# The first 36 expert slots from a table of their own, laid among the last router batches, and the experts' second bias added by TensorE

## The chip, the core and the metric

The kernel runs on one core of a Trainium2 chip. The metric is the device time of one execution in microseconds (us). Before the change the median of three runs is 496.59 us (496.16 to 502.69).

## The reference, cut to what matters

The input is 32 sequences of 256 tokens with 128 features, 8192 tokens in all. First comes a gated linear attention block with 16 heads and a small feed-forward part. Then each token goes to a router that picks the best two of 8 experts and, of these, keeps the result of the higher-numbered one:

```
x = _layernorm(x + attention_block(x))                     # 8192 x 128
scores   = softmax(x @ gate_w + gate_b)                    # 8 experts
topk_s, topk_i = top_k(scores, 2)
dispatch = the two scores at their experts, 0 elsewhere
for i in range(8):
    wi = dispatch[:, i:i+1]
    h  = relu(x * wi @ w1[i] + b1[i])                      # 128 -> 512
    y  = h @ w2[i] + b2[i]                                 # 512 -> 128
    out = where(wi > 0, y, out)
x = _layernorm(x + out)
```

All of it is float32.

## The kernel before, in words

The kernel has three stages. Each engine has its own list of instructions, written out by hand in order; engines wait for each other on semaphores, and an engine that waits holds up all that stands behind it on its own list.

**Stage A** (16 pairs of sequences) is the attention block. **Stage B** goes over the same 16 items of 512 tokens, four tiles of 128 each: `first_product`, `gelu`, `second_product`, `rows_of` (adds on VectorE, DVE), `stats_of`, `transpose_rows` and `evacuate`, `logits`. The router then works on seven batches of items, `BATCHES = ((0, 2), (2, 5), (5, 8), (8, 11), (11, 13), (13, 15), (15, 16))`, that is 8, 12, 12, 12, 8, 8 and 4 tiles. For batch q, ScalarE (ACT) does `rstd(q)`, `exps(q)` and `norm_rows(q, ...)`, DVE does `logits_of`, `shift_of`, `choice_of` (19 small operations, each waiting for the one before) and `places_of`, and TensorE (PE) counts with `prefix(q)` (bf16 matmuls, L405 and L407). `places_of` gives each token its row in a DRAM area per expert (`expert_regions`). GpSimd (POOL) then stores each tile with one scatter (L573), 64 in all; scatter g of a batch waits until scatter g-2 of the batch has landed.

**Stage C** treats the experts' rows in 71 slots of 128 rows each (64 tiles, and up to 7 blocks that are not full). It begins with a table that DVE makes after the last `places_of` (L770 to L796): for each slot its expert and its first row. SyncE (SP) first writes a pad record behind each expert's last row (8 DMAs, L662), then loads the first 8 `slab`s (w1 and b1 of a slot's expert, 258 KB each, L651), then waits for all scatters, and then loads the records of each slot (L685, 65 KB) and further slabs. A slot goes through the engines in steps; in step k the engines work on different slots:

- ACT scales the rows of slot k-1 (L757); PE transposes slot k-2 (L714) and ACT copies the result (L737); PE multiplies slot k-3 with w1 (four matmuls, L708); ACT does bias and relu of half of it (L743), DVE the other half (L804); PE makes the y product of slot k-4 (four matmuls, L723) in one of two PSUM banks, `bank[6 + s]`; DVE adds the rows with the bias (L812), then takes mean and variance (L814, L817); ACT makes the reciprocal root (L750, L752), DVE the normed rows of slot k-5 (L823), and POOL scatters them to the output (L850).
- POOL also adds b2 of the slot's expert to the loaded rows: it copies the row numbers (L844) and writes `xb` (L845), which L812 reads.

Each f32 matmul shows as two records in the trace, so L708 and L723 have eight a slot, a transpose one.

Work around the change: `second_product(i)` on PE needs `rows_of(i - 1)`; PE's list ends with `second_product(15)`, `transpose_rows(15)`, `logits(15)`, `prefix(5)`, `prefix(6)`, and then stage C. ACT's list ends with `rstd(5)`, `exps(5)`, `norm_rows(5, 0, 4)`, `evacuate(15)`, `norm_rows(5, 4, 8)`, `rstd(6)`, `exps(6)`, `norm_rows(6, 0, 4)`, and stage C.

## Time and profile before

| | |
|---|---|
| median of three runs | 496.59 us |
| span of the profiled execution | 491.9 us |
| PE busy | 418.2 us (85%) |
| DVE busy | 365.8 us (74%) |
| ACT busy | 345.9 us (70%) |
| POOL busy | 346.4 us (70%) |
| mean granted TensorE clock | 0.926 of full speed |
| DMA | 62.42 MB, 127 GB/s mean |

The profile is of one execution; all times in it are in us from its start. A line names an engine and a line of the kernel (L708), what it writes and reads, and how many instructions are merged into it; in square brackets stands how long the engine was idle before and what ended that. [...]

### The profile page before, as it was taken

The numbers are of one execution on the slowest core, as the hardware profiler recorded it, in microseconds if no ns is written. First come the engines' busy times: TensorE is split into PE (matmuls) and PEld (weight loads), VectorE is DVE, ScalarE is ACT, GpSimd is POOL, SyncE is SP. The second block draws the span as 40 slices with busy tenths as digits, with TensorE's granted clock in tenths as the row PEclk, the third lists the DMA queues.
The fourth block names the chain that finished last, engine by engine and source line by source line (L and its number), as shares of the span: only waits on it lengthen the run. The fifth ranks groups of instructions, "written<-read, shape, count | busy, mean of one in ns | idle before, by whom it ended". The sixth has DMA issues, their size and how long they took to land.

```text
span 491.9 us, 10725 instructions
## 1 busy us (share of the span) xinstructions
PE 418.2 (85%) x2755; PEld 339.0 (69%) x2755; DVE 365.8 (74%) x1205; ACT 345.9 (70%) x981; POOL 346.4 (70%) x393
## 2 busy tenths in 40 slices
PE   5868999999999988999999895002999999999994
PEld 3326776666666665778877685001999999999994
DVE  4378999998898989447778766820577787778884
ACT  2639688888889878878896876101577777777773
...
DMA packets 44669, 62.42 MB, mean 127 GB/s; under 512 B 6703, under 2 KB 30130, under 8 KB 42561
## 3 DMA queue, kind: packets, MB, share of 16 engines
...
q8 instruction: 24, 0.39, 0.4%
q10 hardware_dynamic: 288, 0.34, 0.3%
q14 instruction: 37, 0.30, 0.2%
...
## 4 chain that ended last, share of the span: by engine, by line
PE 43%; POOL 24%; issue 16%; DMA 7%; DVE 6%; ACT 3%; POOLq 0%; SPq 0%; ACTq 0%; DVEq 0%
PE bank L723 14%; PE bank L708 13%; POOL states L1690 12%; PE bank L379 5%; DMA expert_regions<-row_buffers,row_i 4%; POOL slab L1696 4%; POOL row_buffers L1681 3%; PE bank L355 3%; POOL x_sb L1708 3%; POOL expert_regions L573 2%; PE bank L714 2%; PE bank L986 1%; PE bank L392 1%; DMA kv<-values_by_head 1%; PE bank L1011 1%
## 5 line engine op out<-in xcount | busy, mean ns | idle before, releaser
L850 POOL DMA_INDIRECT out_rows<-x_sb x71 | 71.0, 999 | 35.8 <-issue 25.8
L573 POOL DMA_INDIRECT expert_regions<-row_buffers,row_i x64 | 63.2, 988 | 45.9 <-DMA expert_regions<-row_buffers,row_i 18.3
L723 PE MATMUL bank<-ew,x_sb 128*128 x568 | 79.9, 284 | 0.1
L1690 POOL TENSOR_TENSOR states<-states,queries 128x1024 f32<-128x1024 f32 x32 | 74.9, 2362 | 5.7 <-DVE states L1527 5.7
L708 PE MATMUL bank<-x_sb,slab 128*128 128x128 f32 x568 | 77.0, 280 | 0.9 <-ACT x_sb L737 0.9
L1527 DVE TENSOR_TENSOR_SCAN states<-bank,kv 128x512 f32<-128x512 f32 x64 | 73.0, 1203 | 0.1
L708 PEld LDWEIGHTS bank<-x_sb,slab 128*128 128x128 f32 x568 | 70.7, 196 | 1.6 <-issue 1.6
L723 PEld LDWEIGHTS bank<-ew,x_sb 128*128 128x128 f32 x568 | 69.4, 193 | 2.5 <-issue 0.3
L986 PE MATMUL bank<-states,con 128*128 128x256 f32 x256 | 60.4, 381 | 0.4 <-DVE row_buffers L1543 0.4
L804 DVE TENSOR_SCALAR x_sb<-bank,slab 128x128 f32<-128x128 f32 x142 | 42.8, 343 | 22.9 <-PE bank L708 22.9
L986 PEld LDWEIGHTS bank<-states,con 128*128 128x128 f32 x256 | 47.5, 190 | 7.7 <-issue 1.9
L952 PE MATMUL bank<-ht,wc 128*64 128x256 f32 x320 | 45.4, 415 | 7.4 <-DVE kv L1518 5.2
L757 ACT ACTIVATE x_sb<-x_sb 128x128 f32<-128x128 f32 x71 | 27.5, 387 | 27.7 <-DMA x_sb<-expert_regions 27.7
L737 ACT ACTIVATE x_sb<-bank 128x128 f32<-128x128 f32 x71 | 19.7, 277 | 37.6 <-PE bank L714 37.6
L952 PEld LDWEIGHTS bank<-ht,wc 128*64 128x64 f32 x320 | 22.0, 144 | 34.4 <-issue 30.9
L743 ACT ACTIVATE x_sb<-bank,slab 128x128 f32<-128x128 f32 x142 | 43.9, 365 | 0.7 <-PE bank L708 0.6
L714 PE MATMUL bank<-con,x_sb 128*128 128x128 f32 x71 | 19.9, 281 | 26.4 <-ACT x_sb L757 26.4
L1518 DVE SCALAR_TENSOR_TENSOR kv<-bank,bias,kv 128x2048 f32<-128x2048 f32 x16 | 37.5, 2341 | 3.1 <-DMA kv<-values_by_head 3.1
L379 PE MATMUL bank<-w,kv 128*128 128x128 f32 x256 | 35.8, 300 | 3.1 <-ACT kv L420 2.6
L1011 PE MATMUL bank<-wo,row_buffers 128*128 128x256 f32 x128 | 31.6, 390 | 6.6 <-DVE row_buffers L1543 6.6
L379 PEld LDWEIGHTS bank<-w,kv 128*128 128x128 f32 x256 | 33.9, 213 | 4.6 <-ACT kv L420 3.2
L812 DVE TENSOR_TENSOR x_sb<-bank,x_sb 128x128 f32<-128x128 f32 x71 | 20.7, 292 | 18.9 <-PE bank L723 18.1
...
## 6 DMA issues: line engine op xcount, KB each, us to landing
...
out_rows<-x_sb POOLq DMA_INDIRECT x71, 3.6
expert_regions<-row_buffers,row_i POOLq DMA_INDIRECT x64, 2.3
...
```

The lines of the kernel that those rows point to most:

```text
L379: ins = pe.matmul(bank[7][:, g * P:(g + 1) * P], u_t[:, i % 2, m, g * P:(g + 1) * P], w2[:, m, :], start=(m == 0), stop=(m == 1))
L573: pool.indirect_dma_start(out=regions, out_offset=bass.IndirectOffsetOnAxis(ap=row_i[:, q, g:g + 1].bitcast(U32), axis=0), in_=rec[:, ring ...
L708: ins = pe.matmul(bank[2 + 2 * (c // 2) + s][:, (c % 2) * P:(c % 2 + 1) * P], slab[:, q, c * P:(c + 1) * P], c_xwt[:, s, :], start=True, s ...
L723: ins = pe.matmul(bank[6 + s][:, 0:D], c_ht[:, s, c * P:(c + 1) * P], ew2[:, bass.ds(e * HC + c * D, D)], start=(c == 0), stop=(c == HC - 1))
L743: ins = act.activation(c_ht[:, s, c * P:(c + 1) * P], bank[2 + s][:, c * P:(c + 1) * P], ACT.Relu, bias=slab[:, q, H + c:H + c + 1])
L804: ins = dve.tensor_scalar(c_ht[:, s, c * P:(c + 1) * P], bank[4 + s][:, (c - 2) * P:(c - 1) * P], slab[:, q, H + c:H + c + 1], 0.0, ALU.ad ...
L850: pool.indirect_dma_start(out=out, out_offset=bass.IndirectOffsetOnAxis(ap=c_id[:, q:q + 1].bitcast(U32), axis=0), in_=c_y[:, q, :], in_of ...
L952: ins = pe.matmul(to[b * KD:(b + 1) * KD, col:col + T], wc[:, w:w + KD], ht[:, i % 2, b * T:(b + 1) * T], start=True, stop=True)
L986: ins = pe.matmul(bank[4][:, w * T:(w + 1) * T], sel_v[:, v, :], states[:, i % 2, at:at + T], start=(v == 0), stop=(v == VL - 1))
L1518: dve.scalar_tensor_tensor(kv3, bank[1][:, 0:T].unsqueeze(1).to_broadcast([P, DV, T]), bias[:, B_K:B_K + 1], kv3, ALU.add, ALU.mult).then_ ...
L1527: ins = dve.tensor_tensor_scan(states[:, s, v * T:(v + 2) * T], bank[7][:, :], kv[:, s, v * T:(v + 2) * T], 0.0, ALU.mult, ALU.add)
L1690: pool.tensor_tensor(half, half, queries[:, s, :].unsqueeze(1).to_broadcast([P, VL, T]), ALU.mult).then_inc(q_applied, 1)
```

## The change

Slots 0 to 35 are taken from blocks that are already full when the first four batches (44 of 64 tiles) are placed: of 44 tiles at least 37 blocks are full. They get a table of their own, `slot_table(0)`, on DVE between `places_of(3)` and `rows_of(12)`; the table of the other 35, `slot_table(1)`, is made in three pieces between expert steps 9 to 11. The records of slots 0 to 35 are loaded once batches 0 to 3 are scattered; the pads are written at slot 20. The buffers of stage C now lie over `h2t`, not over `x_sb`, and the slabs are loaded once the gates are done with their place. The expert steps stand as `expert_step(k)` in the lists of PE, ACT and DVE among the last router operations (`choice_of(6)` in four parts), and POOL's output scatters (`store`) among the scatters of batches 5 and 6. `stats_of(15)` now comes before `places_of(5)`. There are 16 record buffers in place of 8.

L844, L845 and `xb` are gone. In their place `split_bias` (three DVE operations on 1024 elements, ahead of `choice_of(0)`) splits b2 into three bf16 parts, and PE adds them to each slot's y product with one more bf16 matmul (`three`, `bias_rows`). The y product has one bank (7) and not two, so each waits for the z-add of the slot before (`z_added`); the transpose has one bank (4).

```diff
+BATCHES = ((0, 2), (2, 5), (5, 8), (8, 11), (11, 13), (13, 15), (15, 16))
+EARLY_BATCHES = 4
+EARLY_TILES = 4 * BATCHES[EARLY_BATCHES - 1][1]
+EARLY = (EARLY_TILES - E + 1) // 4 * 4
+LATE = SLOTS - EARLY
...
-            def choice_of(q):
+            def choice_of(q, part=None):
...
+                if part in (None, 3):
+                    dve.wait_ge(picked_ready, q + 1)
...
+        RECORDS_C, SLABS_C, ACT_CHUNKS, PADS_AT = 16, 8, 2, 20
+        STEPS_C = SLOTS + 5
...
+            sp.wait_ge(o_scaled, PAIRS)
             sp.wait_ge(table_ready, 1)
...
+            for k in range(SLABS_C):
+                if k % 2 == 0:
+                    rows_and_firsts(k)
+                bring_slab(k)
+
+            sp.wait_ge(w1_done, 2 * over_items)
+            for q in range(EARLY_BATCHES):
                 all_scattered(sp, q)
+            for k in range(SLOTS):
+                if k == PADS_AT:
+                    pad_regions()
+                if k == EARLY:
+                    sp.wait_ge(table_ready, 2)
+                if k >= SLABS_C:
                     if k % 2 == 0:
                         rows_and_firsts(k)
+                    sp.wait_ge(relu_act, k - SLABS_C + 1)
+                    sp.wait_ge(relu_dve, k - SLABS_C + 1)
+                    bring_slab(k)
+                if k == EARLY:
+                    for q in range(EARLY_BATCHES, len(BATCHES)):
+                        all_scattered(sp, q)
+                    sp.wait_ge(padded, 16 * E)
+                    sp.wait_ge(pad_out, 16)
+                if k >= RECORDS_C:
+                    j = k - RECORDS_C
+                    sp.wait_ge(out_sc[j % 8], 16 * (j // 8 + 1))
+                bring_records(k)
...
+            def expert_step(k):
+                item, s = k - 3, (k - 3) % 2
+                if live(item):
+                    pe.wait_ge(slab_ld[item % SLABS_C], 16 * (item // SLABS_C + 1))
                     pe.wait_ge(xwt_evac, item + 1)
 
                     for c in range(HC):
+                        to = bank[2 + s] if c < ACT_CHUNKS else bank[s]
+                        at = (c if c < ACT_CHUNKS else c - ACT_CHUNKS) * P
+                        ins = pe.matmul(to[:, at:at + P], slab[:, item % SLABS_C, c * P:(c + 1) * P], c_xwt[:, s, :],
+                                        start=True, stop=True)
                     ins.then_inc(h_done, 1)
+                item, s = k - 2, (k - 2) % 2
+                if live(item):
                     pe.wait_ge(xw_done, item + 1)
+                    pe.transpose(bank[4][:, 0:P], c_xw[:, s, :], ident).then_inc(xwt_done, 1)
+                item, s = k - 4, (k - 4) % 2
+                if live(item):
                     e = expert(item)
 
                     pe.wait_ge(relu_act, item + 1)
                     pe.wait_ge(relu_dve, item + 1)
+                    need(pe, z_added, item)
                     for c in range(HC):
+                        pe.matmul(bank[7][:, 0:D], c_ht[:, s, c * P:(c + 1) * P],
+                                  ew2[:, bass.ds(e * HC + c * D, D)], start=(c == 0), stop=False)
+
+                    pe.matmul(bank[7][:, 0:D], three[:, :], bias_rows[:, bass.ds(e, D)], start=False,
+                              stop=True).then_inc(y2_done, 1)
                     if item % 4 == 3 and item + 1 < SLOTS:
                         expert(item + 1)
 
...
+            def split_bias():
+                c = bias_split
+                c.start(0)
+                dve.wait_ge(e_ld, 16 * len(expert_loads))
+                dve.wait_ge(eps_ready, 4)
+                c.link(dve.scalar_tensor_tensor(bias_left, eb2.bitcast(BF16)[:, 1::2], not_first[:, :], eb2, ALU.mult,
+                                                ALU.add))
                 c.join(dve)
+                c.link(dve.scalar_tensor_tensor(eb2, bias_left.bitcast(BF16)[:, 1::2], not_second[:, :], bias_left,
+                                                ALU.mult, ALU.add))
+                c.join(dve)
+                c.link(dve.tensor_copy(bias_rows[:, :], eb2.bitcast(BF16)[:, 1::2]))
+                c.end()
+            def slot_table(part, piece=None):
+                first, n, tiles_in = ((0, EARLY, EARLY_TILES), (EARLY, LATE, NTILE))[part]
+                c = dve_tab
+                def then(ins):
+                    c.link(ins)
+                    c.join(dve)
+                big = tab_big[:, 0:E * tiles_in].rearrange("p (e j) -> p e j", e=E)
+                ge = tab_ge[:, 0:n * E].rearrange("p (j e) -> p j e", e=E)
+                js = con[:, C_J:C_J + n]
+                if piece in (None, 0):
+                    c.start(part)
+                    then(dve.scalar_tensor_tensor(tab_cnt[:, :], next_row[:, :], 1.0 - P if part == 0 else 0.0,
+                                                  con[:, C_BASE:C_BASE + E], ALU.add, ALU.subtract))
+                    then(dve.tensor_tensor(big, tab_cnt[:, :].unsqueeze(2).to_broadcast([P, E, tiles_in]),
+                                           con[:, C_128:C_128 + tiles_in].unsqueeze(1).to_broadcast([P, E, tiles_in]),
+                                           ALU.is_gt))
+                    then(dve.tensor_reduce(tab_n[:, :], big, AX, ALU.add))
+                    if part == 1:
+                        dve.wait_ge(done_ready, 2)
+                    then(dve.tensor_tensor(tab_left[:, :], tab_n[:, :], tab_done[:, 0:E], ALU.subtract))
+                    then(dve.tensor_tensor(tab_skip[:, :], tab_n[:, :], tab_done[:, 1:E + 1], ALU.subtract))
+                if piece in (None, 1):
+                    then(dve.tensor_tensor_scan(tab_end[:, :], ones[:, 0:E], tab_left[:, :], 0.0, ALU.mult, ALU.add))
+                    then(dve.tensor_tensor(ge, js.unsqueeze(2).to_broadcast([P, n, E]),
+                                           tab_end[:, :].unsqueeze(1).to_broadcast([P, n, E]), ALU.is_ge))
+                    then(dve.tensor_reduce(slot_e[:, 0:n], ge, AX, ALU.add))
+                    then(dve.tensor_tensor(ge, ge, tab_skip[:, :].unsqueeze(1).to_broadcast([P, n, E]), ALU.mult))
+                    then(dve.tensor_reduce(slot_start[:, 0:n], ge, AX, ALU.add))
+                if piece in (None, 2):
+                    then(dve.scalar_tensor_tensor(slot_start[:, 0:n], js, tab_done[:, 0:1], slot_start[:, 0:n], ALU.add,
+                                                  ALU.subtract))
+                    then(dve.scalar_tensor_tensor(slot_row[:, 0:n], slot_e[:, 0:n], float(REGION / P), slot_start[:, 0:n],
+                                                  ALU.mult, ALU.add))
+                    then(dve.tensor_scalar(slot_row[:, 0:n], slot_row[:, 0:n], float(E * REGION / P), float(P), ALU.min,
+                                           ALU.mult))
+                    then(dve.tensor_scalar(slot_e[:, 0:n], slot_e[:, 0:n], float(E - 1), float(P), ALU.min, ALU.mult))
+                    dve.tensor_copy(slot_ei[:, first:first + n], slot_e[:, 0:n])
+                    dve.tensor_copy(slot_fields[:, first:first + n, 1], slot_e[:, 0:n])
+                    dve.tensor_copy(slot_fields[:, first:first + n, 0], slot_row[:, 0:n]).then_inc(table_ready, 1)
+                    c.end()
+                    if part == 0:
+                        dve.tensor_scalar(tab_most[:, :], tab_end[:, :], float(EARLY), None, ALU.min).then_inc(done_ready, 1)
+                        dve.wait_ge(done_ready, 1)
+                        dve.tensor_copy(tab_done[:, 0:1], tab_most[:, 0:1])
+                        dve.tensor_tensor(tab_done[:, 1:E], tab_most[:, 1:E], tab_most[:, 0:E - 1],
+                                          ALU.subtract).then_inc(done_ready, 1)
+            def expert_step(k):
+                item, s = k - 3, (k - 3) % 2
+                if live(item):
                     dve.wait_ge(h_done, item + 1)
-                    for c in range(2, HC):
-                        ins = dve.tensor_scalar(c_ht[:, s, c * P:(c + 1) * P], bank[4 + s][:, (c - 2) * P:(c - 1) * P],
-                                                slab[:, q, H + c:H + c + 1], 0.0, ALU.add, ALU.max)
+                    for c in range(ACT_CHUNKS, HC):
+                        at = (c - ACT_CHUNKS) * P
+                        ins = dve.tensor_scalar(c_ht[:, s, c * P:(c + 1) * P], bank[s][:, at:at + P],
+                                                slab[:, item % SLABS_C, H + c:H + c + 1], 0.0, ALU.add, ALU.max)
                     ins.then_inc(relu_dve, 1)
-                if live(4):
-                    item, s, q = k - 4, (k - 4) % 2, (k - 4) % SLOTS_C
+                item, z = k - 4, (k - 4) % 4
+                if live(item):
+                    dve.wait_ge(y2_done, item + 1)
+                    dve.tensor_tensor(c_z[:, z, :], bank[7][:, 0:D], rc[:, item % RECORDS_C, 0:D],
+                                      ALU.add).then_inc(z_added, 1)
+                    dve.wait_ge(z_added, item + 1)
...
             second_product(15)
             transpose_rows(15)
             logits(15)
+            expert_step(2)
+            expert_step(3)
             prefix(5)
+            for k in range(4, 9):
+                expert_step(k)
             prefix(6)
-
-            phase_c_pe(pe)
+            for k in range(9, STEPS_C):
+                expert_step(k)
...
             norm_rows(5, 0, 4)
             evacuate(15)
+            expert_step(1)
+            expert_step(2)
             norm_rows(5, 4, 8)
             rstd(6)
+            expert_step(3)
             exps(6)
+            expert_step(4)
             norm_rows(6, 0, 4)
-
-            phase_c_act(act)
+            for k in range(5, STEPS_C):
+                expert_step(k)
...
+            dve.memset(tab_done[:, :], 0.0)
+            dve.memset(slot_tab[:, SLOTS * 2:], 0)
+            dve.memset(slot_ei[:, SLOTS:], 0)
+            dve.memset(three[:, :], 0.0)
+            dve.memset(not_first[:, :], -1.0)
+            dve.memset(not_second[:, :], -1.0).then_inc(eps_ready, 1)
+            dve.wait_ge(eps_ready, 3)
+            dve.memset(three[0:3, :], 1.0)
+            dve.memset(not_first[0:1, :], 0.0)
+            dve.memset(not_second[0:2, :], 0.0).then_inc(eps_ready, 1)
...
             logits_of(0)
             rows_of(4)
+            split_bias()
             choice_of(0)
...
             choice_of(3)
             places_of(3)
+            slot_table(0)
             rows_of(12)
...
             rows_of(15)
             choice_of(5)
+            stats_of(15)
             places_of(5)
-            stats_of(15)
             logits_of(6)
+            expert_step(3)
             shift_of(6)
-            choice_of(6)
+            choice_of(6, 0)
+            expert_step(4)
+            choice_of(6, 1)
+            expert_step(5)
+            choice_of(6, 2)
+            expert_step(6)
+            choice_of(6, 3)
+            expert_step(7)
             places_of(6)
-
-            phase_c_dve(dve)
+            dve.tensor_copy(pad_i[:, :], next_row[:, :]).then_inc(pads_ready, 1)
+            expert_step(8)
+            expert_step(9)
+            slot_table(1, 0)
+            expert_step(10)
+            slot_table(1, 1)
+            expert_step(11)
+            slot_table(1, 2)
+            for k in range(12, STEPS_C):
+                expert_step(k)
...
-            phase_b_pool(pool)
-            phase_c_pool(pool)
+            scatter = phase_b_pool(pool)
+            store = phase_c_pool(pool)
+            for q in range(5):
+                scatter(q, 0, tiles(q))
+            scatter(5, 0, 4)
+            store(0)
+            scatter(5, 4, 6)
+            store(1)
+            scatter(5, 6, 8)
+            store(2)
+            store(3)
+            scatter(6, 0, 1)
+            store(4)
+            scatter(6, 1, 2)
+            store(5)
+            scatter(6, 2, 4)
+            for item in range(6, SLOTS):
+                store(item)
```

## Rows read from the trace of the kernel before

**Rows 1.** The page, the span in 40 equal slices, busy tenths of PE.
```profile
PE   5868999999999988999999895002999999999994
```

**Rows 2.** Busy time by stretch: PE, PEld, DVE, ACT, POOL busy, clock, DMA share, GB/s.
```profile
290.00:312.00 22.00, 11.49 (x71) 9.52 (x70) 16.19 (x84) 14.92 (x33) 14.56 (x16) 0.64 0.14 47
312.00:340.00 28.00, 0.30 (x5) 0.22 (x5) 9.26 (x36) 0.26 (x2) 14.80 (x16) 0.50 0.44 135
348.00:420.00 72.00, 72.00 (x622) 70.82 (x621) 56.70 (x220) 52.99 (x217) 55.13 (x104) 1.00 0.72 195
```

**Rows 3.** Chain that ended last, 330 to 345 us: start, us, what.
```profile
335.00 2.32 DMA expert_regions<-row_buffers,row_i
...
340.38 0.46 PE bank L714
```

**Rows 4.** Timeline of POOL: scatters 1, 44, 57 and 61 (start, us, what).
```profile
240.94 1.14 POOL L573 DMA_INDIRECT expert_regions<-row_buffers,row_i  x1 [14.11 <-DVE row_i L559]
...
301.69 0.97 POOL L573 DMA_INDIRECT expert_regions<-row_buffers,row_i  x1 [0.31 <-ACT row_buffers L445]
...
322.90 0.96 POOL L573 DMA_INDIRECT expert_regions<-row_buffers,row_i  x1 [1.96 <-DMA expert_regions<-row_buffers,row_i]
...
331.17 0.97 POOL L573 DMA_INDIRECT expert_regions<-row_buffers,row_i  x1 [0.31 <-issue]
```

**Rows 5.** Chain that ended last, 385 to 395 us, part of one slot.
```profile
392.09 0.11 PE bank L714
392.20 0.92 PE bank L723 x8
```

**Rows 6.** Timeline, 305 to 352 us: PE in the first slots.
```profile
344.00 2.05 PE L708 MATMUL bank<-x_sb,slab 128*128 128x128 f32 x8 [0.46 <-ACT x_sb L737]
...
346.05 1.66 PE L723 MATMUL bank<-ew,x_sb 128*128 x8
...
347.55 1.06 PE L708 MATMUL bank<-x_sb,slab 128*128 128x128 f32 x8
```

**Rows 7.** Timeline of PE: logits(15), and the last two y products.
```profile
303.48 1.87 PE L392 MATMUL bank<-gate_c,states 128*128 128x8 f32 x8 [0.69 <-ACT states L428]
...
482.93 2.36 PE L723 MATMUL bank<-ew,x_sb 128*128 x16
```

**Rows 8.** Timeline of DVE, 394 to 397 us.
```profile
394.60 0.60 DVE L804 TENSOR_SCALAR x_sb<-bank,slab 128x128 f32<-128x128 f32 x2
395.19 0.29 DVE L812 TENSOR_TENSOR x_sb<-bank,x_sb 128x128 f32<-128x128 f32 x1
...
396.40 0.60 DVE L804 TENSOR_SCALAR x_sb<-bank,slab 128x128 f32<-128x128 f32 x2
```

**Rows 9.** Timeline of DVE: a 2048-element operation, and places_of(0).
```profile
190.28 2.35 DVE L1518 SCALAR_TENSOR_TENSOR kv<-bank,bias,kv 128x2048 f32<-128x2048 f32 x1 [1.11 <-DMA kv<-values_by_head]
...
239.63 0.23 DVE L551 TENSOR_TENSOR states<-bank,next_row 128x64 f32<-128x64 f32 x1 [0.92 <-PE bank L407]
```

**Rows 10.** Timeline, 281 to 290 us: rows_of(12) and what waits for it.
```profile
282.04 0.69 DVE L462 TENSOR_TENSOR x_sb<-bank,x_sb 128x512 f32<-128x512 f32 x1
...
282.78 1.12 PE L368 MATMUL bank<-con,x_sb 128*128 128x128 f32 x4 [1.70 <-DVE x_sb L462]
```

**Rows 11.** Timeline of DVE, 315 to 323 us: the slot table.
```profile
315.81 0.24 DVE L774 TENSOR_TENSOR tab_cnt<-next_row,con 128x8 f32<-128x8 f32 x1
...
317.79 0.75 DVE L784 TENSOR_TENSOR kv<-con,tab_end 128x568 f32<-128x568 f32 x1
...
322.37 0.19 DVE L796 CAST slot_tab<-slot_row 128x71 int32<-128x71 f32 x1
```

**Rows 12.** Timeline of DVE: the first operation of choice_of(6).
```profile
310.33 0.19 DVE L519 SCALAR_TENSOR_TENSOR states<-states,con 128x32 f32<-128x32 f32 x1
```

**Rows 13.** Timeline of PE, 262 to 265 us: bf16 matmuls of prefix(2).
```profile
263.73 0.50 PE L407 MATMUL bank<-picked,ones 128*128 128x96 bf16 x12
```

**Rows 14.** Timeline of DVE, 0 to 4 us.
```profile
3.71 0.29 DVE L1447 TENSOR_SCALAR wl<-packed 128x128 f32<-128x128 f32 x1 [1.33 <-DMA packed<-in_packed]
```

337 lines of the change are left out of this document (131 added, 206 removed).

## Prediction

> **What bounds the kernel now.** I read the page first, by its 40 slices [rows 1]: PE is at eight or nine tenths in nearly all slices after the first third, but at 5, 0, 0 and 2 in four of them. The busy time by stretch [rows 2] says which stage that is. From 290 to 312 us it is half idle (11.49 of 22), from 312 to 340 us it does nothing (0.30 of 28, clock 0.50) while POOL still works, and from 348 to 420 us, the expert slots, it is full. So the slots are bound by PE and the hole ahead of them by something else. The chain of waits [rows 3] names it: the 64th scatter, then the first load of records, then PE at 340.38. POOL's list [rows 4] shows why the scatters end so late: the first starts at 240.94, the 44th at 301.69, the 64th at 335.00 [rows 3], a mean of 1.41 us apart up to the 44th. POOL's scatter queue, not the router on DVE, ends last. The change lets the first 36 slots go when the 44th scatter has landed; that is 20 scatters less.
>
> **One slot in the steady state** [rows 5]: 0.92 us for L723, as much for L708, 0.11 for the transpose L714. From the end of slot 0's y product (346.05 + 1.66 = 347.71) to the end of slot 70's (482.93 + 2.36 = 485.29) [rows 6, 7] it is 137.58 / 70 = 1.965 us a slot. DVE's cycle, L804 to L804, is 1.80 us [rows 8], so DVE is close behind PE.
>
> **The change, step 1: when can slot 0's transpose run?** Two things must be ready.
> Records first. The three instructions of split_bias stand ahead of choice_of(0) on DVE. L1518 does 2048 elements in 2.35 us [rows 9], so 1024 take about 1.17, and the three, with a copy that may be cheaper, about 3.3 us. What is queued behind them is choice_of(0), places_of(0) and POOL's first scatter; DVE stood idle 0.92 us before places_of(0) (it waited for PE) [rows 9], so the scatters start 2.4 us later: the 44th at 304.1. The eight slab loads now fall among batch 3's scatters. Before, they fell among the last: four intervals from 322.90 to 331.17 took 8.27 us [rows 4] where 4 x 1.41 = 5.65 is usual, 2.6 us more. So the 44th starts at about 306.7. From the start of the last scatter to PE's transpose it was 340.38 - 335.00 = 5.38 us [rows 3]; the same here gives 312.1.
> PE second. It takes slot 0 after logits(15), which ended at 303.48 + 1.87 = 305.35 [rows 7]. slot_table(0) now stands on DVE in front of rows_of(12), which ran at 282.04 at once after places_of(3), and for which PE waited 1.70 us [rows 10]; so all that follows moves by the table's length. The old table took from 315.81 to 322.56, 6.75 us [rows 11]. Its four instructions on 568 elements (0.75) shrink to 288 elements, which between 0.75 for 568 and 0.24 for 8 [rows 11] is about 0.5, two on 512 to 352 (0.55): minus 1.3. The two subtractions and the three small ones that fill tab_done add about 0.3 to 0.9. Taken: 5.7 us, so PE is free at 311.1.
> The later counts: 312.1 against 340.38, a gain of 28.3 us. Bounds: 30 if split_bias and slabs hide, 25 if the slab loads hold the scatters twice as long. The table stands behind the rows of batch 3 (done when rows_of(12) starts at 282.04) and its twelve scatters end at 302.7, so they cannot be moved by it; the rows of batches 4 and 5 move by 5.7 us and still come before POOL wants them.
>
> **Step 2: the first ten slots are not at full pace.** Before, from slot 0's transpose to the end of slot 9's y product it was 347.71 + 9 x 1.965 - 340.38 = 25.0 us. Now DVE has to pass the rest of the router between them. It starts logits_of(6) at about 316: ACT has expert_step(1) and (2) and four rows of norm_rows before rstd(6), and all but the first waits for slot 0's transpose. Then, from 316: logits_of(6) 1.0, nine expert steps of 1.80 (the first two lack 2.3 us of it), choice_of(6) and places_of(6) together 5.4 (from 310.33 [rows 12] to the table's start at 315.81 [rows 11], less 0.1), a wait of some 1.2 for prefix(6), which PE does only after step 8, and slot_table(1) 5.8: together 16.2 - 2.3 + 1 + 5.4 + 1.2 + 5.8 = 27.3, so 343.3; slot 9's relu and y product (1.6) end at 345. That is if PE never holds DVE up. In these steps PE has 2 us of work in each 3. After gaps it ran at the low level: from 290 to 312 us, half idle, the mean clock was 0.64 [rows 2], and an L708 of the first slots took 2.05 us instead of 1.06 [rows 6]. [...] I take three falls at 1.5 us each, 4.5 in all: slot 9 ends at 349.5, 37.4 us after 312.1. Loss: 37.4 - 25.0 = 12.4 us. Bounds: 8 (no fall) and 18 (ten steps at 3.9, all at the low clock).
>
> **Step 3: b2 on PE.** It takes L844 and L845 off POOL, which is not the bound (55.13 of 72 [rows 2]), so nothing by itself; it adds one bf16 pass of 128 columns to each slot where PE is full. Only short bf16 passes are in the trace: 12 in 0.50 us, 8 to 96 columns [rows 13], 0.042 each. One f32 record of 128 columns, the transpose, is 0.11 [rows 5]. PE is full, so a gain is excluded. I take 0.075: 61 slots after slot 9 make 4.6 us (2.6 to 6.7). [...]
> The single bank 7 for y adds a wait: slot i's y product needs z_added of slot i-1. DVE's L812 takes 0.29 us [rows 8] and follows the product's end at once; PE has L708 and L714 (1.0 us) in between. Cost nothing, hidden by these; without that cover it is 0.5 us a slot. Single bank 4: the product before it needs xwt_evac anyway. POOL's stores now share its queue with the last 20 scatters, at 1.27 to 1.41 each; by slot 6 that is 15 instructions, 21 us, from about 325: one or two slots behind DVE, and c_y has eight buffers. SP issues the eight pads at slot 20, with slabs eight slots (16 us) ahead: hidden. Nine small memsets and a wait at the start fit into 1.33 us in which DVE waited for packed [rows 14]. The tail after the last y product stays 6.6 us (485.29 to 491.9).
>
> **Sum.** 28.3 - 12.4 - 4.6 = 11.3 us less: 491.9 - 11.3 = 480.6 for the span. The median of the runs shown is 4.7 us above the profiled span (496.59 - 491.9), so 485.3; I say 485.
>
> **Rivals.**
> [...]
> *B, better cover.* DVE's queue alone decides (8 lost, not 12.4), the bf16 pass costs 0.05 and the start is 29.5 earlier: 29.5 - 8 - 3 = 18.5, time 478. For it: each slow spell may fall where DVE is behind anyway.
> *C, slower than before.* The one bank for y becomes the slot's bound: z-add late behind DVE's other work (its cycle has only 0.17 us to spare against 1.965), PE waits in front of every y product. If all cover goes, 70 x 0.5 = 35 us: time 520. It cancels the gain at 11.3 / 70 = 0.16 us a slot, and is slower by 2% at 0.30. Against: relu of the same step stands before the z-add in both kernels, and L708 and L714 lie between the two y products.
> *D, records come late:* if slabs and split_bias cost 5 us more, 490; counted with A.
>
> **Chances.** Forecast (480 to 488.5) 0.50, A and D (488.5 to 494) 0.28, B (475 to 480) 0.14, C 0.08. About 2%, here 486.7 and 506.5, is what a measurement can tell from no change. Of the forecast's 0.50 some 0.40 lies under 486.7; with B 0.54 faster; same 0.39; slower 0.07. Range 477 to 492.
>
> **What would show it.** Right: slot 0's transpose at about 312; 44th scatter at about 307; slot 9's y product ends near 349; then 2.04 us a slot with PE full; pads between slots 12 and 20 without a gap. Wrong: PE idle before y with DVE's z-add as the releaser (C), L708 at 2.05 us in most of 313 to 350 (A), a slot of 1.99 or less, or the first record load well after 312.

## The result, and the profile after

The changed kernel takes 482.0 us (median of four runs, 480.13 to 482.33); the kernel before, on the same chip in the same session, 496.7 (496.16 to 502.69). The ratio is 0.971, 95% interval 0.968 to 0.974: faster. 485 was forecast, with 477 to 492 as the range; that is a gain of 11.6 us forecast and 14.7 measured. The kernel before has medians of 491.3 to 496.7 in the sessions of this study, the changed one 482.0 and 482.4 in two; so below, ratios are to the runs of before on the same chip, and single stages are compared between traces. A few us between medians of different sessions are no finding: the session of e1 to e4 has 491.3 for the kernel before, all others 495.5 to 496.7.

The page of the changed kernel, the span and the line of [rows 1]:

```profile
span 480.1 us, 10473 instructions
...
PE   5958999998999987899999938558799999999993
```

The hole of two empty slices is gone. What is left of it is two slices at 5 (300 to 324 us). The slice at 3 (276 to 288 us) is new: there PE waits for `rows_of(12)`, behind `slot_table(0)` on DVE, for 7.47 us where it waited 1.70 before [rows 10]:

```profile
287.25 1.11 PE L371 MATMUL bank<-con,x_sb 128*128 128x128 f32 x4 [7.47 <-DVE x_sb L465]
```

The windows of the changed kernel (columns as in [rows 2]):

```profile
290.00:312.00 22.00, 15.40 (x98) 13.36 (x96) 16.02 (x80) 13.30 (x27) 12.55 (x14) 0.73 0.35 118
312.00:348.00 36.00, 26.19 (x205) 23.74 (x205) 25.00 (x109) 20.31 (x76) 25.39 (x26) 0.88 0.57 148
348.00:420.00 72.00, 71.94 (x630) 70.10 (x629) 54.73 (x211) 50.78 (x208) 35.37 (x36) 1.00 0.76 204
```

From 312 us on PE works, and the slots after 348 are still bound by it. POOL has 35.37 us of work there instead of 55.13 [rows 2]. How the slots begin, from the timeline of the changed kernel (PE, ACT, SP, POOL and DVE; L582 is the scatter, L395 the router product, L778 the scaled rows, L734 the transpose, L728 and L743 the h and y products, L862 the z-add):

```profile
307.87 1.87 PE L395 MATMUL bank<-gate_c,states 128*128 128x8 f32 x8 [0.69 <-ACT states L431]
310.65 0.96 POOL L582 DMA_INDIRECT expert_regions<-row_buffers,row_i  x1 [0.30 <-DVE row_buffers L551]
313.23 3.95 SPq L654 DMA_DIRECT2D h2t<-expert_regions  x8
315.33 0.40 ACT L778 ACTIVATE h2t<-h2t 128x128 f32<-128x128 f32 x1 [7.51 <-DMA h2t<-expert_regions]
315.79 0.48 PE L734 MATMUL bank<-con,h2t 128*128 128x128 f32 x1 [6.04 <-ACT h2t L778]
316.72 2.04 PE L728 MATMUL bank<-h2t,slab 128*128 128x128 f32 x8 [0.46 <-ACT h2t L758]
319.33 0.23 DVE L559 TENSOR_TENSOR states<-bank,next_row 128x64 f32<-128x64 f32 x1 [7.49 <-PE bank L410]
322.01 1.15 PE L743 MATMUL bank<-ew,h2t 128*128 x8 [0.62 <-DVE h2t L856]
...
340.26 1.15 PE L743 MATMUL bank<-ew,h2t 128*128 x8 [1.22 <-DVE h2t L862]
343.96 1.15 PE L743 MATMUL bank<-ew,h2t 128*128 x8 [1.37 <-DVE h2t L862]
346.92 1.15 PE L743 MATMUL bank<-ew,h2t 128*128 x8 [0.69 <-DVE h2t L862]
...
472.34 1.15 PE L743 MATMUL bank<-ew,h2t 128*128 x8 [0.73 <-DVE h2t L862]
```

The 44th scatter starts at 310.65, the record load behind it at 313.23, slot 0's transpose at 315.79. PE had been free since 309.74, DVE and ACT waited 7.5 us each: DVE because places_of(5) needs `prefix(5)`, which stands behind expert steps 2 and 3 on PE. Slot 9's y product starts at 346.92.

Three distances tell where the time went: the start of slot 0's transpose (T0), from there to the start of slot 9's y product (mixed), and from there to the end of slot 70's y product (61 slots). T0, mixed, 61 slots and the span are of one profiled execution each; median and ratio are of all executions of a run.

| kernel | T0 | mixed | 61 slots | span | median | ratio to before |
|---|---|---|---|---|---|---|
| before [rows 3, 6, 7] | 340.4 | 24.0 | 120.9 | 491.9 | 491.3 to 496.7 | |
| changed | 315.8 | 31.1 | 126.6 | 480.1 | 482.0 | 0.971 |
| e1 no bias product | 314.0 | 30.6 | 121.4 | 472.6 | 474.4 | 0.962 (0.956 to 0.969) |
| e2 b2 on PE alone | 338.2 | 23.8 | 125.1 | 493.5 | 498.5 | 1.013 (1.009 to 1.017) |
| e3 three batches | 310.5 | 32.0 | 126.5 | 475.5 | 478.1 | 0.971 (0.964 to 0.979) |
| e4 router first | 317.2 | 28.5 | 125.9 | 478.5 | 481.6 | 0.976 (0.970 to 0.983) |
| e5 changed again | 314.4 | 30.9 | 126.6 | 478.4 | 482.4 | 0.974 (0.968 to 0.980) |
| e6 b2 on POOL | 313.2 | 32.4 | 121.6 | 473.6 | 476.1 | 0.962 (0.955 to 0.968) |
| e7 table spread | 315.4 | 28.6 | 126.7 | 477.3 | 476.9 | 0.962 (0.956 to 0.968) |
| e8 four slabs | 313.6 | 31.9 | 126.4 | 478.4 | 479.6 | 0.967 (0.961 to 0.973) |
| e9 two y banks | 312.7 | 31.3 | 126.0 | 476.5 | 479.7 | 0.970 (0.964 to 0.976) |
| e10 mixture, 3 batches | 312.6 | 32.1 | 127.2 | 478.3 | 479.0 | 0.966 (0.960 to 0.972) |
| e11 mixture, 4 batches | 311.3 | 31.4 | 127.3 | 476.6 | 478.8 | 0.968 (0.962 to 0.974) |
| e12 b2 by stage | 313.5 | 27.6 | 122.9 | 470.5 | 473.4 | 0.959 (0.951 to 0.967) |

For the changed kernel: 24.6 gained at T0, 7.1 lost in the mixed stretch, 5.7 in the 61 slots, 11.8 in all, as the spans say (491.9 - 480.1). Five executions have the same instructions up to T0 (changed, e1, e5, e7, e9): 312.7 to 315.8, mean 314.5. A difference of 3 us at T0 between two single traces is thus no finding. Taking 2% as the least that counts, e2 is no change from the kernel before, e4 is unclear, and all others are faster.

### The profile page after: what moved, and what is told of

It is laid out like the page before. It is cut to its first block, busy times and chain, and to the rows that moved or that the text cites. A ratio compares the mean times of both kernels' runs of the same rounds, so it can differ in the third digit from the quotient of the medians.

```text
span 480.1 us, 10473 instructions
## 1 busy us (share of the span) xinstructions
PE 422.5 (88%) x2826; PEld 340.9 (71%) x2826; DVE 370.0 (77%) x1236; ACT 346.1 (72%) x981; POOL 302.3 (63%) x251
## 4 chain that ended last, share of the span: by engine, by line
PE 41%; POOL 23%; issue 16%; DVE 13%; DMA 3%; ACT 3%; DVEq 0%; POOLq 0%; SPq 0%; ACTq 0%
PE bank L728 13%; PE bank L743 12%; POOL states L1764 12%; PE bank L382 5%; POOL slab L1770 4%; POOL row_buffers L1755 3%; POOL x_sb L1782 3%; PE bank L358 3%; PE bank L734 2%; PE bank L1021 1%; DMA kv<-values_by_head 1%; PE bank L1046 1%; DVE h2t L856 1%; PE bank L395 1%; PE bank L371 1%
## 5 line engine op out<-in xcount | busy, mean ns | idle before, releaser
L886 POOL DMA_INDIRECT out_rows<-h2t x71 | 70.2, 988 | 68.4 <-DVE h2t L876 60.1
L582 POOL DMA_INDIRECT expert_regions<-row_buffers,row_i x64 | 61.5, 961 | 51.6 <-DMA expert_regions<-row_buffers,row_i 21.9
L743 PE MATMUL bank<-ew,h2t 128*128 x568 | 77.5, 279 | 6.2 <-DVE h2t L862 4.6
L728 PE MATMUL bank<-h2t,slab 128*128 128x128 f32 x568 | 80.8, 286 | 0.7 <-ACT h2t L758 0.5
L743 PEld LDWEIGHTS bank<-ew,h2t 128*128 128x128 f32 x568 | 68.8, 191 | 9.0 <-issue 8.2
L728 PEld LDWEIGHTS bank<-h2t,slab 128*128 128x128 f32 x568 | 70.5, 195 | 3.4 <-issue 2.0
L764 ACT ACTIVATE h2t<-bank,slab 128x128 f32<-128x128 f32 x142 | 43.9, 365 | 0.8 <-PE bank L728 0.7
L856 DVE TENSOR_SCALAR h2t<-bank,slab 128x128 f32<-128x128 f32 x142 | 42.9, 344 | 0.1
L1573 DVE SCALAR_TENSOR_TENSOR kv<-bank,bias,kv 128x2048 f32<-128x2048 f32 x16 | 37.4, 2340 | 3.1 <-DMA kv<-values_by_head 3.1
L862 DVE TENSOR_TENSOR h2t<-bank,h2t 128x128 f32<-128x128 f32 x71 | 20.6, 291 | 22.5 <-PE bank L746 22.3
L1046 PEld LDWEIGHTS bank<-wo,row_buffers 128*128 128x128 f32 x128 | 23.2, 190 | 15.4 <-DVE row_buffers L1598 12.4
L778 ACT ACTIVATE h2t<-h2t 128x128 f32<-128x128 f32 x71 | 27.5, 387 | 7.5 <-DMA h2t<-expert_regions 7.5
```

The lines of the kernel that those rows point to most:

```text
L582: pool.indirect_dma_start(out=regions, out_offset=bass.IndirectOffsetOnAxis(ap=row_i[:, q, g:g + 1].bitcast(U32), axis=0), in_=rec[:, ring ...
L728: ins = pe.matmul(to[:, at:at + P], slab[:, item % SLABS_C, c * P:(c + 1) * P], c_xwt[:, s, :], start=True, stop=True)
L743: pe.matmul(bank[7][:, 0:D], c_ht[:, s, c * P:(c + 1) * P], ew2[:, bass.ds(e * HC + c * D, D)], start=(c == 0), stop=False)
L764: ins = act.activation(c_ht[:, s, c * P:(c + 1) * P], bank[2 + s][:, c * P:(c + 1) * P], ACT.Relu, bias=slab[:, item % SLABS_C, H + c:H + ...
L856: ins = dve.tensor_scalar(c_ht[:, s, c * P:(c + 1) * P], bank[s][:, at:at + P], slab[:, item % SLABS_C, H + c:H + c + 1], 0.0, ALU.add, AL ...
L886: pool.indirect_dma_start(out=out, out_offset=bass.IndirectOffsetOnAxis(ap=rc[:, q, D + 1:REC].bitcast(U32), axis=0), in_=c_y[:, item % 8, ...
```

## The experiments

**e1: the bias product left out** (b2 is missing from the output; its split stays).

```diff
-                    pe.matmul(bank[7][:, 0:D], three[:, :], bias_rows[:, bass.ds(e, D)], start=False,
-                              stop=True).then_inc(y2_done, 1)
+                    ins.then_inc(y2_done, 1)
```

> The changed kernel without the bf16 matmul L746; split_bias stays on DVE. b2 is left out of the output. Theory (the bf16 pass and what follows it cost 0.09 us a slot on a full PE): 61 steady slots x 0.09 = 5.6 us, up to 6.5 us for all 71, less than the changed kernel, so 475.5 to 476.5 us against 482.0, and a steady slot of 1.965 us. Rival (the slot grew for another reason, the single y bank or the record and slab traffic): steady slot stays at 2.03 or more and the time at 480 or more.

The 61 slots take 121.4 instead of 126.6 us, 0.084 a slot, and a steady slot is 1.98 us instead of 2.06. So the slot did not grow for another reason, the rival. The median, 474.4, is 1.1 below the expected 475.5 to 476.5; it comes from the session with the faster kernel before, and the ratio falls only from 0.971 to 0.962. One slot in the chain that ended last, of the changed kernel and of e1 (start, us, what):

```profile
391.16 0.06 PE bank L746
391.22 0.95 PE bank L728 x8
392.17 0.11 PE bank L734
392.28 0.94 PE bank L743 x8
```
```profile
389.31 0.90 PE bank L728 x8
390.20 0.11 PE bank L734
```

The product shows as 0.06 us, and the h product behind it as 0.95 where it is 0.90 without: the price has two places.

**e2: in the kernel before, only b2 moved to PE** (split_bias, the bias product, the add off POOL; two y banks kept).

```diff
-                                ew2[:, bass.ds(e * HC + c * D, D)], start=(c == 0), stop=(c == HC - 1))
+                                ew2[:, bass.ds(e * HC + c * D, D)], start=(c == 0), stop=False)
+                    pe.matmul(bank[6 + s][:, 0:D], three[:, :], bias_rows[:, bass.ds(e, D)], start=False,
+                              stop=True).then_inc(y2_done, 1)
```

> The kernel before with b2 moved to PE alone (split_bias in the same place on DVE, L845 off POOL, two y banks kept, one table after all batches). Theory: the part alone is a loss: 70 slots x 0.06 to 0.09 = 4.2 to 6.4 us, and the scatters start 2.1 us later, so 6.3 to 8.5 us slower than before, about 503 to 505. Rival (POOL's freed time or the shared work beside DVE gives something back): same as before within 2 us. If the slot here is 2.02 and not 2.05, the rest of the 0.09 comes from the single y bank or from the fuller overlap in the changed kernel.

498.5 against 491.3 us: 1.3% slower, by an interval that excludes 1, though under 2%. The 7.2 us lie in the expected 6.3 to 8.5; the expected 503 to 505 assumed a slower kernel before. The 61 slots are 4.1 us longer, 0.068 a slot. This part of the change, alone, is a loss, as the sum had it. POOL's freed time bought nothing in the slots.

**e3: early table after three batches, 24 early slots.**

```diff
-EARLY_BATCHES = 4
+EARLY_BATCHES = 3
```

> The changed kernel with the early table after batch 2 (32 tiles, 24 early slots). Theory: slot 0 waited for the 44th scatter (315.79 us) though PE was ready at 309.7; with 32 scatters enough, the transposes start when PE is ready, near 310 to 311, and as DVE's hole of 7.5 us closes, slot 9 ends some 5 us earlier: 477 us. The late slots from 24 on need the last scatter (about 347) at about 360, no stall. Rival 1: DVE's queue is the bound of the mixed stretch anyway and was not waiting in effect; slot 9 ends at the same time, 481 to 483. Rival 2: the table 13 us earlier stands in a stretch where PE is full and costs its 5.3 us there: 482 or more.

T0 comes at 310.5, at the end of the last router product (310.6): now PE and not the records decides it. That is 4.0 us before the mean of the unchanged code and 2.3 before the earliest of it. The mixed stretch is 1 us longer, and 3 us would stay. The times do not show them: 478.1 looks like 3.9 less than 482.0, but on its own chip the kernel before has 491.3, and the ratio is 0.971, that of the changed kernel. Whether three batches are a gain is open.

The longer mixed stretch has a cause that the trace shows. With 47 late slots the second piece of `slot_table(1)` has four operations of 0.55 us where the changed kernel, with 35, has 0.45, PE waits 1.75 us for the z-add behind it, and the granted clock falls to 0.50:

```profile
338.69 1.90 PE L743 MATMUL bank<-ew,h2t 128*128 x8 [1.75 <-DVE h2t L862]
```
```profile
340.00:342.00 2.00, 2.00 (x11) 1.94 (x11) 1.83 (x10) 0.00 (x0) 1.70 (x2) 0.50 0.55 192
```

The y product takes 1.90 us there and the h product behind it 1.99, where the changed kernel has 1.15 and 1.11. This is the fall that the prediction had feared for the changed kernel.

**e4: the router first.** `prefix(5)` and `prefix(6)`, and DVE's and ACT's router work of batch 6, stand ahead of expert steps 3 and on.

```diff
+            prefix(5)
             expert_step(2)
             expert_step(3)
-            prefix(5)
-            for k in range(4, 9):
-                expert_step(k)
             prefix(6)
-            for k in range(9, STEPS_C):
+            for k in range(4, STEPS_C):
```

> The changed kernel with the rest of the router (prefix(5), places_of(5), logits_of(6), choice_of(6)) put ahead of the first expert steps on PE, ACT and DVE, into the 7.5 us in which DVE waited. Theory: slot 0's transpose stays at about 315.8 (the records decide), choice_of(6) and places_of(6), 5.4 us, leave the mixed stretch, slot 9 ends at 342 to 343 instead of 348, time 476 to 477. Rival (DVE's hole is not free, the operations there delay slot 0's relu and each step after it): time 481 or more.

The mixed stretch is 2.5 us shorter than the mean of the traces with the old order (31.0), less than was expected; from 322.9 to 338 us PE works without a gap and is the bound. But T0, expected to stay, came later than in any trace of the old order (317.2), and by the edit itself. The 44th scatter starts at 309.04, 1.6 us earlier than in the changed kernel, yet from it to T0 it is 8.2 us instead of 5.1. ACT's list now has `exps(6)` ahead of slot 0's scaling (L778), and `exps(6)` waits for DVE's `logits_of(6)`:

```profile
309.04 1.01 POOL L582 DMA_INDIRECT expert_regions<-row_buffers,row_i  x1 [0.31 <-ACT row_buffers L448]
316.64 0.23 ACT L456 ACTIVATE states<-states 128x32 f32<-128x32 f32 x1 [1.16 <-DVE states L507]
316.78 0.39 ACT L778 ACTIVATE h2t<-h2t 128x128 f32<-128x128 f32 x1
```

So 3.0 us lost at T0 stand against 2.5 won in the mixed stretch, and the time gives nothing back (ratio 0.976). The edit does not tell whether DVE's idle 7.5 us can be used: an order that keeps `exps(6)` behind slot 0's scaling was not run.

**e5: the changed kernel again**, as a control in a second session.

> The changed kernel as it is, beside the three kernels below on one chip. Both theories: 482 us again (480.1 to 482.3 were seen), and its trace gives the same bounds: slot 0's first transpose at 315.8, y of slot 9 at 346.9, a slot of 2.06 us after that. If the kernel before again has medians that differ by 4 to 5 us between sessions, only the distance between kernels of this call is read.

482.4. Its trace has T0 at 314.4 and slot 9's y product at 345.3, where 315.8 and 346.9 were expected; from T0 on it is the same within 0.3 us.

**e6: b2 back on POOL**, added in place in the record buffer once ACT has read it.

```diff
+                pool.wait_ge(xw_done, item + 1)
+                hold(pool)
+                pool.tensor_tensor(x, x, eb2[:, bass.ds(e, D)], ALU.add).then_inc(xb_done, 1)
```

> The changed kernel with the experts' b2 added on GpSimd again, in place in the record buffer after ScalarE has read it; no bias product, no split of b2 on VectorE. Theory (the b2 part of the change costs 0.08 us for each of the 61 slots behind the mixed stretch and delays the first scatter): a slot of 1.98 us instead of 2.06, 61 x 0.08 = 4.9 us less, and the first scatter 2 us earlier with the record load of slot 0 one to two us earlier, so 6 to 7 us below the changed kernel of this call, about 475. Rival (GpSimd becomes the bound once the early slots share it with the last 20 scatters; in the trace of the kernel before, the add was 0.43 us and the store 1.00 us, a scatter takes 1.3): in slots 0 to 9 it has 20 scatters, 10 adds and 10 stores = 26 + 4 + 10 = 40 us of work in 31 us of slots; if stores and adds then hold up VectorE's z-add, y of slot 9 starts 5 to 9 us later than by the theory and the whole is no faster than the changed kernel, 480 to 484.

476.1, 6.4 less than the control beside it. The slots give 5.0 of it; a steady slot is 1.98 us, as in e1, which has no add at all. The mixed stretch is 1.5 us longer than in e5, but not through the rival: DVE did not wait for POOL once. Its own operations are longer: added up over those that both traces have between slots 0 and 9, by 2.5 us. The largest case is one operation of choice_of(6), in e6 with two of POOL's adds beside it, and in e5 (start, us, what):

```profile
319.48 0.79 DVE L525 TENSOR_TENSOR states<-con,rev 128x32 f32<-128x32 f32 x1
319.69 0.84 POOL L878 TENSOR_TENSOR h2t<-h2t,kv 128x128 f32<-128x128 f32 x2
```
```profile
320.75 0.19 DVE L525 TENSOR_TENSOR states<-con,rev 128x32 f32<-128x32 f32 x1
```

0.79 us instead of 0.19; by these records DVE's operation started 0.21 us before the first of POOL's and ran on beside it. The traces show the two side by side, not what makes the one longer. Of the 12 operations that are longer by more than 0.08 us, 4 have an add beside them by the records, the other 8 a scatter or a store, which e5 has too; so that the adds cause all of the 2.5 us is not shown. It cost nothing where PE is the bound: in the steady slots (380 to 440 us) DVE's normed rows take 427 ns in e6 and 353 in e1, which has no add, and a slot is 1.98 us in both.

**e7: the second table one instruction per step**, from step 12 on.

```diff
-            slot_table(1, 0)
-            expert_step(10)
-            slot_table(1, 1)
-            expert_step(11)
-            slot_table(1, 2)
-            for k in range(12, STEPS_C):
+            second_table = slot_table_by_one(1)
+            for k in range(10, STEPS_C):
                 expert_step(k)
+                if k >= 12:
+                    next(second_table, None)
```

> The changed kernel with the second slot table issued one VectorE instruction per expert step from step 12 on, instead of in three pieces of 2.2, 2.2 and 1.6 us behind steps 9, 10 and 11. Theory (the three pieces are what makes the single y bank cost something: TensorE waits 1.22, 1.37 and 0.69 us for the z-add there): these waits go, y of slot 9 starts 3 us earlier, the kernel is 2 to 3.3 us faster, about 479. Rival (VectorE has no slack in a steady slot either: 1.56 us of back-to-back work in a slot of 2.06): the 6 us of table work come back as longer steps 12 to 26, the last y is where it was, 481 to 483.

The mixed stretch is 28.6 instead of 30.9 us, the 61 slots are as long as before. PE's waits from 314 to 350 us, first e5, then e7 (who waits, for whom: us in total, times, longest):

```profile
PE bank L743 <- DVE h2t L862: 3.4, 4, 1.3
```
```profile
PE bank L743 <- DVE h2t L877: 0.3, 1, 0.3
```

(L877 is the z-add there.) The other traces with the uncut table have such waits at the same pieces, so they were the table's, and they are hidden when it is cut up: DVE has room in a PE-bound slot (61 slots 126.7 us, 126.6 in e5). The median, 476.9, is 5.5 us lower, more than the trace of the slowest of its four runs (479.1) accounts for; that rest is not explained.

**e8: only four slabs ahead of the records.**

```diff
-            for k in range(SLABS_C):
+            for k in range(4):
```

> The changed kernel with only slabs 0 to 3 loaded ahead of the records, and slabs 4 to 7 each behind the record load of slots 0 to 3. Theory (the eight slab loads of 258 KB between 287 and 300 us slow the scatters and lengthen the step from the first scatter to the 44th, 67.65 us against 60.75 before): half of the slab loads gone from that stretch gives back half of the loss, so the 44th scatter starts 2 to 4 us earlier and slot 0's first transpose moves with it, but not under the end of the router product of batch 6 (309.7) plus the transposes' own work; 479 to 480.5. Rival (the delay comes from the slot table and the split of b2 on VectorE, not from the slabs): scatters where they were, 482.

479.6 against 482.4, with overlapping intervals. From the 32nd to the 44th scatter it is 18.3 us in e8, 17.9 to 20.5 in the five traces with all eight slabs (mean 19.6), 16.4 before. The other two traces with four slabs, e11 and e12, have 18.5 and 18.3; but e4 with eight has 19.0, and e6 with eight and no split of b2 has 18.7. The direction fits, 1.3 of the extra 3.2 us; T0 at 313.6 lies inside the spread of unchanged code. Not settled by itself; the waits of POOL, in the part on the prediction, say more.

**e9: two y banks.**

```diff
-                    need(pe, z_added, item)
+                    need(pe, z_added, item - 1)
+                    y_bank = bank[7] if item % 2 == 0 else bank[5]
```

> The changed kernel with two banks for y in turn (7 and 5; bank 5 is free once the last router logits are read), so that a y product waits for the z-add of two slots before and not of the last one. Theory (the single bank costs only where VectorE has other work between two slots: 1.22, 1.35 and 0.65 us of TensorE waits at the three pieces of the second table, and a steady slot is not touched): y of slot 9 starts 1 to 3 us earlier, a steady slot stays at 2.06, the whole 479 to 481.5 where the changed kernel gave 482.0 and 482.4. Rival C of the prediction (single bank lengthens every slot): a steady slot falls well under 2.06 and the whole by 6 us or more. Second rival (VectorE itself is the bound of the mixed stretch, so the bank only moves the wait from y to the h products): no change, 482.

The mixed stretch (31.3) and the steady slot (2.06) are as they were. PE's waits only changed their name (314 to 350 us):

```profile
PE bank L746 <- ACT h2t L767: 2.3, 2, 1.4
PE bank L746 <- issue: 1.4, 3, 0.6
PE bank L746 <- DVE h2t L859: 0.2, 1, 0.2
```

(L746 is the y product there.) ACT is named, but its part of the relu that this product reads was done two us before. DVE's part (L859), behind the first piece of the table, ends at 337.31, 0.2 us before the product:

```profile
336.70 0.61 DVE L859 TENSOR_SCALAR h2t<-bank,slab 128x128 f32<-128x128 f32 x2
337.51 1.15 PE L746 MATMUL bank<-ew,h2t 128*128 x8 [0.95 <-ACT h2t L767]
```

It is the same at the other two pieces (relu done at 341.00 and 343.78, products at 341.21 and 343.99). So the second rival holds: DVE's list sets the pace there, not the bank. The lower median goes with an earlier T0 (312.7), in unchanged code.

**e10 and e11: mixtures.** e10 has three batches, b2 on POOL and the spread table (steps 10 to 18); e11 four batches, b2 on POOL, the spread table, four slabs.

> A version meant to beat both: early table after three batches (24 early slots), b2 added on GpSimd in place with the adds put between the last scatters, second table spread over steps 10 to 18. Theory (the three gains are of different stretches and add up): from the changed kernel's 482.2, -3.9 (start, as three batches alone gave), -6.3 (b2, as on GpSimd alone gave), -3.3 to -5.5 (table spread) = 466.5 to 468.7. Rival (VectorE is the bound of the mixed stretch, and with 24 early slots more router work falls into it, under GpSimd adds that lengthen VectorE's f32 operations): start and spread gain only half, 472 to 475.

> The same without the earlier table (36 early slots of four batches), but with b2 on GpSimd, the second table one instruction per step and four slabs ahead of the records. Theory (gains add up): 482.2 - 6.3 (b2) - 3.3 to 5.5 (spread) - 2.8 (slabs) = 467.6 to 469.8. Rival (the start is then bound by TensorE's last router product of batch 6, at 310 to 311.5 us, not by the records): the slabs' part gives nothing on top, 470.5 to 472.5.

Both were expected under 470 by adding up the gains and came out at 479. DVE's waits from 311 to 360 us, e10, then e11:

```profile
DVE h2t L856 <- POOL h2t L893: 7.4, 5, 2.1
```
```profile
DVE h2t L860 <- POOL h2t L897: 8.4, 5, 2.5
```

The z-add waits for POOL's add. The gains don't add up, since each uses the same slack: with DVE's pieces gone, POOL's list (20 scatters at 1.27, a store with an add behind it at 1.64) is the next bound of the same stretch. Part of the loss lies behind slot 9, where the scatters still run: a slot is 2.00 us from slot 15 on, but the 61 slots take 127.2 and 127.3 us, against 121.6 in e6. Against e7's mixed stretch and e6's slots e11 is 8.6 us longer, about what DVE waits. (The start had also been counted at 3.9 us in e10, from medians of two sessions; see e3.) One example, e11's timeline:

```profile
348.00 0.99 POOL L903 DMA_INDIRECT out_rows<-h2t  x1 [0.30 <-issue]
348.98 0.50 POOL L897 TENSOR_TENSOR h2t<-h2t,kv 128x128 f32<-128x128 f32 x1
349.58 0.29 DVE L860 TENSOR_TENSOR h2t<-bank,h2t 128x128 f32<-128x128 f32 x1 [2.07 <-POOL h2t L897]
350.12 1.74 PE L743 MATMUL bank<-ew,h2t 128*128 x8 [2.34 <-DVE h2t L860]
```

PE's gap of 2.34 us is followed by a fall of the clock (0.63 and 0.52 in the four us from 350), and the y product takes 1.74 us and the next h product 1.91.

So b2 on PE did have a use after all: it keeps POOL free while the last scatters run. That use ends with slot 15 or so, its price of 0.084 us goes on to slot 70.

**e12: b2 by stage.** On PE for slots 0 to 15, on POOL from slot 16; b2's split cut in three and put into DVE's gaps; spread table; four slabs.

```diff
+                    if item < B2_ON_PE:
+                        ins = pe.matmul(bank[7][:, 0:D], three[:, :], bias_rows[:, bass.ds(e, D)], start=False, stop=True)
+                    ins.then_inc(y2_done, 1)
...
             shift_of(2)
+            split_bias(0)
             rows_of(8)
...
+            split_bias(1)
             rows_of(11)
...
+            split_bias(2)
             rows_of(13)
```

> A version meant to beat both, after the two mixtures before it came out at 479 because VectorE's z-add waited 7 to 8 us for GpSimd's b2 adds, which stood between the last 20 scatters. Here b2 comes by TensorE for slots 0 to 15 and by GpSimd (in place, after ScalarE's read) from slot 16 on, when the scatters are over; its split into rows is cut into three VectorE instructions that stand where VectorE waited for TensorE anyway (before the rows of tile groups 8, 11 and 13, where it was idle 2.89, 1.93 and 2.69 us; each piece takes 0.7 to 1.3); the second table goes one instruction per step from step 12 on; four slabs ahead of the records. Theory (GpSimd was the bound of the two mixtures, and only because of the scatters): no wait of the z-add for GpSimd, a slot of 2.06 up to slot 15 and 1.98 after it; from the 476.9 us of the spread table alone, -55 x 0.08 = -4.4 and -1 to -2 for a first scatter 2 us earlier: 470 to 472. Rival (GpSimd's add lengthens VectorE's operations beside it, or GpSimd with 1.65 to 1.75 us of add and store in a slot of 1.98 has no room to catch up with the stores it is behind by): the slot stays at 2.04 or more, or the z-add waits for GpSimd again, 475 to 479.

473.4, ratio 0.959 (0.951 to 0.967): 22.0 us below the kernel before of the same session; the changed kernel was 14.7 and 13.6 below it in its sessions (ratios 0.971 and 0.974). No wait of DVE for POOL is left, mixed 27.6, 61 slots 122.9. Of the windows of e12:

```profile
312.00:348.00 36.00, 33.66 (x261) 31.57 (x262) 28.62 (x130) 23.19 (x90) 23.02 (x24) 0.87 0.72 194
```

PE is busy 33.66 of 36 us there, 26.19 in the changed kernel. e12 is the test of the reading of e10 and e11: against e11, which has the adds from slot 0 on, the mixed stretch is 3.8 us shorter and the 61 slots 4.4, and the two differ only in b2 and its split. It missed the expected 470 to 472 by 1.4. T0 is 313.5, now at the end of the last router product (313.6), which in this trace came later than in any other, and the first scatter is at 242.0 and not 2 us earlier. Whether the pieces of the split delay PE is not separated.

## Why the prediction was right, point by point

The span was forecast at 480.6 and came out at 480.1. Its three terms were each off: the first was 3.7 too large a gain, the second 5.3 too large a loss, the third 1.1 too small a loss. That these errors cancel is luck. What was right is the mechanism: the scatters held the slots back, 20 fewer of them let slot 0 go some 25 us earlier, and DVE's list and b2 on PE take back part of it.

**Step 1, the start: 28.3 forecast, 24.6 measured** (25.9 with the mean T0 of 314.5), under the lower bound of 25 in one trace, inside it on the mean. That records and not PE would decide was right: transpose at 315.8, PE free at 309.7 (311.1 forecast). PE came later than before by the path that was told, the table on DVE in front of `rows_of(12)`. The term that was too small is the scatters' delay. The 44th was put at 306.7, it started at 310.65; in the five traces with this code at 307.4 to 310.7. The split of b2 took 3.24 us as worked out (3.3), and first scatters are 1.1 us later in the mean of the nine traces with the split ahead of choice_of(0) (242.5) than of the five without (241.4), not 2.4. But the scatters from the 20th to the 44th took 37.3 to 38.2 us against 33.1 (36.4 in e4). The estimate of 2.6 us from four intervals [rows 4] counted only batch 3 and only the slabs. POOL's waits between these two scatters say what was longer in the changed kernel, here first, and before:

```profile
POOL expert_regions L582 <- DMA expert_regions<-row_buffers,row_i: 10.6, 12, 2.9
```
```profile
POOL expert_regions L573 <- DMA expert_regions<-row_buffers,row_i: 5.5, 13, 0.8
```

The wait for an earlier scatter to land is 5.1 us longer, which is all of the difference. The two longest are 2.05 and 2.92 us, at 290.84 and 297.25, while the eight slabs load (issued at 287.10 to 292.24). From 285 to 300 us a scatter takes 3.9 us from issue to landing, 2.3 before (median):

```profile
expert_regions<-row_buffers,row_i POOLq DMA_INDIRECT x8, 3.9
```
```profile
expert_regions<-row_buffers,row_i POOLq DMA_INDIRECT x12, 2.3
```

So in this trace it is mostly the slab loads, at twice the price that was put on them, and not the longer DVE list (table at 281.1 to 286.5, 5.4 us; 5.7 forecast): waits for rows from ACT are 1.6 us against 1.9. In e5, the same kernel, landings account for 2.3 us more than before and late rows for 2.6, so the shares change from one execution to the next.

**Step 2, the mixed stretch: 12.4 forecast, 7.1 measured** (7.3 to the end of slot 9's product: 32.3 us against 37.4), better than the bound "no fall" (8). Two sub-steps failed. The three falls of the clock did not come. Windows of the changed kernel:

```profile
314.00:320.00 6.00, 3.62 (x22) 3.24 (x22) 0.60 (x4) 3.88 (x13) 3.38 (x5) 0.50 0.62 133
320.00:322.00 2.00, 1.39 (x8) 1.15 (x7) 1.80 (x12) 0.82 (x5) 1.53 (x2) 0.77 0.10 33
322.00:348.00 26.00, 21.18 (x177) 19.35 (x177) 22.60 (x96) 15.61 (x60) 18.78 (x19) 1.00 0.62 166
```

The clock rises once, at 320 to 322 us, and is 1.00 after that (to 420 us), up to 348 us through 4.8 us of gaps of up to 1.37. But longer gaps of PE did come before a fall: 1.75 us in e3 and 2.34 twice in e11, and in the kernel before 1.70 at 282 us and 2.64 at 297 us; while 1.64, 2.19 and 2.28 us in e10 did not. The clock of 0.64 [rows 2], from which the falls were expected, is one fall and not several: it is 1.00 from 286 up to 296 us and 0.50 to 0.53 from there on. So the forecast of three falls was wrong for this kernel, whose longest gap from 322 to 348 us is 1.37 us, and not far off for its neighbours. Three falls at 1.5 us and the bound of ten steps at 3.9 us are terms that no run shows, the author's estimates: the changed kernel has no fall, and the one in e3 cost 1.6 us (y product 1.90 for 1.15, h product 1.99 for 1.11). And a step of DVE was put at 1.80 us, its spacing where PE sets the pace [rows 8]; where DVE sets it, two steps with no router work between them are 333.72 to 335.28, 1.56 us:

```profile
333.72 0.60 DVE L856 TENSOR_SCALAR h2t<-bank,slab 128x128 f32<-128x128 f32 x2
334.24 0.28 DVE L862 TENSOR_TENSOR h2t<-bank,h2t 128x128 f32<-128x128 f32 x1
334.55 0.29 DVE L866 BATCH_NORM_STATS2 h2t<-h2t 128x6 f32<-128x128 f32 x1
334.95 0.18 DVE L869 BATCH_NORM_AGGREGATE h2t<-h2t 128x2 f32<-128x6 f32 x1
335.05 0.32 DVE L876 TENSOR_SCALAR h2t<-h2t 128x128 f32<-128x128 f32 x1
335.28 0.60 DVE L856 TENSOR_SCALAR h2t<-bank,slab 128x128 f32<-128x128 f32 x2
```

Nine steps at 0.24 less are 2.2 us. The two make 6.7 us where the miss is 5.1 (32.3 for 37.4). Against them, `logits_of(6)` starts 4.6 us after T0 (320.34) and not 3.9, since `places_of(5)` also waited for `prefix(5)` until 319.33, a wait that the prediction did not have; the last 0.9 us are not separated. That DVE's list bounds the stretch was right (22.60 of 26 us busy; e7 and e9).

**Step 3, b2: 4.6 forecast, 5.1 to 5.7 measured** (e1 and the trace), 0.084 to 0.092 a slot where 0.075 was taken from a wide range (2.6 to 6.7 us in all). The single bank cost nothing in the steady state, as said.

**The median above the span: 4.7 forecast, 1.9 measured.** The time of an execution is 1.7 to 1.9 us above its own span in the runs here. The rest of the 4.7 was the spread of the kernel before between executions (spans of 488.1 to 496.5 in the later sessions), taken for a fixed distance. This alone turned 482.5 into 485.

**The rivals.** A (490.5, PE at the low clock through all ten mixed steps) fell, for the clock is 1.00 from 322 to 420 us. B (478) had the mixed stretch right and the other two terms wrong. C (520) fell: waits for the z-add are 4.6 us in all, none of them in a steady slot but the last, and e9 shows that a second bank gives nothing even where they occur. D is half true: records were 3.7 us late, where it put 5.
